# GpSimd multiplies the probabilities by the reciprocal ahead of the upper rotary half in place of behind it

**Profile.** One profiled execution on the slowest core, in us unless ns is written; L12 is line 12 of the kernel. 1 busy time (PEld: TensorE's weight loads), 2 busy tenths in 40 slices (PEclk: granted clock), 3 DMA queues, 4 the chain that ended last, 5 costly groups with the idle time before them and its releaser, 6 DMA issues.

```text
span 729.2 us, 17583 instructions
## 1 busy us (share of the span) xinstructions
PE 682.4 (94%) x5834; PEld 417.8 (57%) x5834; DVE 579.0 (79%) x1355; ACT 498.0 (68%) x1151; POOL 348.0 (48%) x568
## 2 busy tenths in 40 slices
PE   6998599999999999999999999999889999999994
PEld 3455366667667667666676676766534444444442
DVE  5778788788897897887887887888678878888863
ACT  4668567566666666777787787787756766767671
POOL 2047356556556555546466465464413343342421
PEclk9958999999999999999999999999999999999998
DMA  8968144533433434325415415515122323232231
GB/s 302 327 216 281 19 120 53 130 94 79 122 86 95 115 76 111 115 47 129 131 36 137 130 36 137 130 36 130 30 45 58 72 59 86 57 72 58 72 73 47
DMA packets 121334, 75.65 MB, mean 104 GB/s; under 512 B 103504, under 2 KB 106960, under 8 KB 121296
## 3 DMA queue, kind: packets, MB, share of 16 engines
q1 hardware_dynamic: 117968, 64.71, 34.8%
q0 software_dynamic: 3328, 10.49, 4.5%
HBM read 46.03 MB, written 4.19 MB: 69 GB/s over the span
## 4 chain that ended last, share of the span: by engine, by line
PE 28%; issue 20%; POOL 19%; ACT 13%; DVE 11%; DMA 4%; SPq 3%; POOLq 1%; ACTq 0%; DVEq 0%
PE bank L671 15%; PE bank L683 7%; POOL tA L1070 5%; POOL pr_all L1101 5%; POOL qrt L1073 4%; DMA tern<-in_wo 3%; ACT pr_all L893 3%; ACT win L861 2%; POOL cs_sb L1044 2%; DVE mx L1539 2%; DVE tB L1481 2%; DVE win L1488 2%; PE bank L666 2%; PE bank L592 1%; DVE x_all L1638 1%
## 5 line engine op out<-in xcount | busy, mean ns | idle before, releaser
L592 PE MATMUL bank<-vo,win 128*128 128x512 f16 x768 | 176.2, 379 | 0.2 <-DVE win L1488 0.2
L893 ACT ACTIVATE pr_all<-bank,nm,factors 128x96 f32<-128x96 f32 x256 | 106.9, 427 | 91.2 <-DVE nm L1542 91.2
L592 PEld LDWEIGHTS bank<-vo,win 128*128 128x128 f16 x768 | 73.1, 98 | 76.6 <-DVE win L1488 0.5
L671 PE MATMUL bank<-tern,xnT 128*128 128x512 bf16 x512 | 116.1, 380 | 0.0
L1070 POOL TENSOR_TENSOR tA<-tA,tB 128x256 f32<-128x256 f32 x64 | 49.7, 777 | 131.5 <-DVE tB L1481 131.5
L1488 DVE TENSOR_TENSOR win<-bank,win 128x512 f16<-128x512 f32 x64 | 44.3, 691 | 56.5 <-ACT win L861 56.5
L671 PEld LDWEIGHTS bank<-tern,xnT 128*128 128x128 bf16 x512 | 47.5, 98 | 60.1 <-issue 7.2
L1105 POOL TENSOR_TENSOR psplit<-pr_all,psplit 128x384 f16<-128x384 f32 x64 | 58.5, 914 | 47.3 <-ACT psplit L867 47.3
L540 PE MATMUL bank<-qcs,projw 128*128 128x128 f16 x768 | 75.0, 219 | 0.0
L1673 DVE SCALAR_TENSOR_TENSOR vo<-bank,small,vo 128x512 f32<-128x512 f32 x64 | 46.5, 748 | 26.6 <-ACT vo L955 15.3
L683 PE MATMUL bank<-tern,vo 128*128 128x512 bf16 x256 | 60.1, 379 | 0.8 <-ACT vo L990 0.8
(11 more groups left out here) (248 smaller groups left out, 1597.5 us busy)
## 6 DMA issues: line engine op xcount, KB each, us to landing
stage<-in_gate SPq DMA_DIRECT2D x16, 512.0 KB, 4.0
stage<-in_val SPq DMA_DIRECT2D x16, 512.0 KB, 4.7
stage<-in_outw SPq DMA_DIRECT2D x16, 512.0 KB, 5.5
tern<-in_wo SPq DMA_DIRECT2D x1, 4096.0 KB, 22.2
vo<-in_ctxT SPq DMA_DIRECT2D x3, 1024.0 KB, 9.7
stage<-in_uqT SPq DMA_DIRECT2D x1, 1536.0 KB, 15.8
vo<-in_ctxT SPq DMA_DIRECT2D x4, 256.0 KB, 5.3
pt_sb<-psplit SPq DMA_TRANSPOSE x64, 3.1
```

Of the source, the lines that this page charges most:

```text
L592: mm = nc.tensor.matmul(ps_out[:, :], ol[u % 2][:, q, j, :], vo[:, h, w, :], start=(h + w + q == 0), stop=(h == H - 1 and w == 1))
L671: mm = nc.tensor.matmul(ps[half][:, :], xqT[:, k, :], w[:, k, c * 512:(c + 1) * 512], start=False, stop=(k == KD - 1))
L893: ins = nc.scalar.activation(pr[u % 2][:, j * KW:(j + 1) * KW], ps_s[u % 2][:, j * KW:(j + 1) * KW], ACT.Exp, scale=sexp, bias=nm[u % 2][: ...
```

**Starting point.**

- median of 3 runs (lowest, highest): 732.16 us (729.83, 733.44)
- profiled execution: its time, its span: 730.98 us, 729.2 us
- busy share of TensorE, VectorE, ScalarE, GpSimd: 94%, 79%, 68%, 48%
- mean granted clock of TensorE: 0.978
- attention loop of 16 tiles: about 95 to 521 us of the span

**Computes.**

```python
q_rope = _rope(q_rope, lq)            # x1*cos - x2*sin, x1*sin + x2*cos
scores = (einsum('bhqd,bkhd->bhqk', q_nope, k_nope)
          + einsum('bhqr,bkr->bhqk', q_rope, k_rope)) * scale
scores = where(good[:, None], scores, NEG)   # a window of 9 keys for each query
attn = softmax(scores, axis=-1)
out = einsum('bhqk,bkhd->bqhd', attn, v).reshape(b, lq, H * HD) @ W_o
```

**Patch.** The function `rope_add` is split: the addition stays where it was, and the multiplication that makes the upper rotary half moves into a new function `rope_high`. In each unit GpSimd now does the addition, the multiplication of the probabilities by the reciprocal, the upper rotary half, and then the lower half of the probabilities. The first unit's upper half is made ahead of the loop, as before.

```diff
                     if W == 1:
                         nc.gpsimd.tensor_tensor(tA[:, :, :], tA[:, :, :], tB[:, :, :], ALU.add).then_inc(S["rope_sum"], 1)
+                        return
+                    wait(pool, S["sc_done"], (G - 1) * W)
+                    nc.gpsimd.tensor_tensor(qrt[g % 2][:, :, :], tA[:, :, :], tB[:, :, :], ALU.add).then_inc(S["qr_ready"], 1)
+
+                def rope_high(i, g):
+                    G = i * NG + g
+                    if W == 1:
                         pool.wait_ge(S["rope_sum"], G + 1)
                         wait(pool, S["sc_done"], G - 1)
                         nc.gpsimd.tensor_tensor(qr16[g % 2][:, 0, :, :], tA[:, :, :], pk12.unsqueeze(2).to_broadcast([P, GH // 2, P]),
                                                 ALU.mult).then_inc(S["rope_hi"], 1)
-                        return
-                    wait(pool, S["sc_done"], (G - 1) * W)
-                    nc.gpsimd.tensor_tensor(qrt[g % 2][:, :, :], tA[:, :, :], tB[:, :, :], ALU.add).then_inc(S["qr_ready"], 1)
...
                         nc.gpsimd.tensor_tensor(p3, p3, rc[u % 2][:, :].unsqueeze(2).to_broadcast([P, HU, KW]),
                                                 ALU.mult).then_inc(S["p_ready"], 1)
+                        if W == 1 and g < NG - 1:
+                            rope_high(i, g + 1)
+                        elif W == 1 and not last:
+                            rope_high(i + 1, 0)
                         if W == 1:
                             pool.wait_ge(S["p_hi"], U + 1)
...
                 rope_add(0, 0)
+                rope_high(0, 0)
                 tile(0)
```

**After the run.** New time over old: 1.0070, so slower.

The changed kernel takes 736.38 us (median of 8 runs, 735.66 to 738.20) against 731.80 us before (8 runs in the same comparison, 729.83 to 733.44). The ratio is 1.0070, with a 95% interval of 1.0058 to 1.0082: slower by 4.6 us, where 25 us had been forecast. The profiled execution has a span of 736.2 us and a mean granted clock of 0.976, about the 0.978 of before, so TensorE's clock doesn't explain the difference.

The account below looks back on a forecast made before the run. TensorE, nearly full, was taken to wait for VectorE's lower rotary half. Delays of 0.8 + 1.0 less 0.2 make 1.6 us a tile, 26 us in 16 tiles, with at most 3 or 4 us given back: 757 us, range 740 to 769.

Parts of the forecast that it names:

- The step that failed: Third and fourth unit: GpSimd's multiplication of the probabilities first makes VectorE's lower rotary half start 1.0 and 0.82 us later.
- What bounds the loop: Attention loop: TensorE's first scores matmul waits for the lower rotary half; transposed probabilities hold it only 2.4 us in 410.
- The direction: Whole kernel: the path ending last is delayed, one with slack hastened; slower by over 0.5%, chance 0.87.
- The fourth unit: GpSimd spends 0.82 us on the probabilities first, so the lower half starts 0.82 us later; counted as 0.8.
- The second unit: VectorE begins the next row maximum about 1 us after the scores, swallowing half a microsecond of delay.
- The third unit: Upper half would end near 408.2, so the lower half starts 1.0 us later, less 0.2 us VectorE can spare.
- the earlier probabilities: Attention loop: they can give back no more than the 3 or 4 us that TensorE waits for them.
- The first unit: VectorE reaches the lower half only after its statistics, so no delay was counted.
- the queues: Rival: VectorE's and TensorE's queues hold lower half and scores anyway; about 729 us; chances 0.05 faster, 0.08 within 0.5%.

**Why the prediction was wrong in size.**

The main cause of the measured outcome, slower by 4.6 us and not by 25: the lower rotary half on VectorE was blocked by the GpSimd multiplication that ran beside it, and by starting later it got out of that multiplication's way. It falls from 0.82, 0.63 and 1.02 us in the second, third and fourth unit of a tile to 0.43 us in each, which is 0.39 + 0.20 + 0.59 = 1.18 us a tile, or 19 us in 16 tiles. When a GpSimd multiplication of the same size was put beside the later lower half, it took 1.03 us again (0.92 in the first unit) and the kernel 768.38 us, 32.0 us above the changed kernel; with that multiplication in another place it stayed at 0.42 us and the kernel took 739.06 us. The 19 us are a sum of lengths and not yet a time: in the run with 768.38 us the lower halves grew by 2.30 us a tile and the units by 1.95, and at that ratio 1.18 us a tile would be worth about 16 us, which is an estimate.

The step that failed: the forecast moved the start of the lower half in the third and fourth unit by the time of GpSimd's multiplication and kept the lengths of VectorE's instructions. In the fourth unit the start did move, by 0.75 us, but the length fell by 0.59. In the third the length fell by 0.20, and even the start moved by only 0.15 us in place of 1.0, because the reciprocal ahead of it came 0.81 us sooner, 0.35 of it by VectorE's lower half of the rotary keys, which was no longer blocked either. The two units changed by -0.06 and +0.11 us, where 0.8 had been forecast for each.

What bounds the loop: the forecast said that the first matmul of the scores waits for the lower rotary half, and that the transposed probabilities hold TensorE up for very little. The second holds: these waits were 2.4 us in the 410 us looked at and are 1.7 now. The first holds for all units of the changed kernel, and for all but the second unit of the kernel before, where the next scores began 0.34 us behind the lower half and straight behind TensorE's own matmuls.

The direction: the path that ends last was delayed and one with slack hastened, hence slower. The direction came out so, though the hastened path gave back something by a way that was not counted (the third unit, below).

The fourth unit: the forecast had the lower half 0.82 us later and the unit 0.8 us longer. It starts 0.75 us later behind the first matmul of the scores, but its end moves by 0.16 us (5.41 + 1.02 = 6.43 to 6.16 + 0.43 = 6.59), and the unit grows by 0.11 us. The trace of the kernel before already showed this one instruction at 1.02 us beside the GpSimd multiplication and at 0.63 us where it overlapped it less.

The second unit: the forecast counted nothing, as VectorE would swallow a delay of half a microsecond. The lower half ends 0.49 us later; 0.20 us of this was spare beside TensorE's own matmuls, and the unit grows by 0.29 us, which the third gives back.

The third unit: a start 1.0 us later, less 0.2 us, was forecast to cost 0.8 us. The lower half starts 0.15 us later behind the first matmul of the scores (7.16 and 7.31 us), and the unit became 0.06 us shorter. Three things came together. The lower half is 0.20 us shorter. The reciprocal comes sooner behind the row maximum (5.63 - 1.95 = 3.68 us, before 6.44 - 2.38 = 4.06), mainly because the lower half of the keys ahead of it, no longer blocked by GpSimd's upper rotary half, takes 0.54 us in place of 0.89. And the row maximum itself comes 0.43 us sooner behind the scores. Of this 0.29 us is the second unit's growth, which VectorE's queue swallows as the forecast had said; the other 0.14 us a tile, about 2 us in all by this estimate, goes with the earlier rounding of the probabilities. With the rounding held back to the upper rotary half, the kernel took 744.35 us, so the earlier probabilities contribute at most 8.0 us; the forecast had allowed them 3 or 4 us, since it counted only TensorE's direct wait for them and not VectorE's place in the queue. Of the 20 us between forecast and result at least some 12 are then left, by difference, to the shorter instructions.

The first unit: no delay was counted, and there is none (6.46 and 6.47 us), since VectorE comes to the lower half late in both kernels.

That the block, and not the queues, is the main reason is seen from the other side as well: with the order before, and a memset of the same extent (which reads nothing) in place of the multiplication, the lower half takes 0.42 us beside it and the kernel 721.78 us, 9.4 us below the kernel before. Part of those 9.4 us may be that the memset is shorter than the multiplication.

The Trainium skill has the rule: the page "SBUF — State Buffer", section "Who interferes with whom", says that "A DVE instruction with two SBUF inputs contends with a GpSimd instruction that reads SBUF, not with one that only writes it", and its section "SBUF: two separate sides" that the one that comes second is stopped until the first has ended. The lower half has two SBUF inputs, and the traces agree on both points: it ends 1.10 to 1.12 us after the start of a reading GpSimd operation, whenever it began itself, and runs at 0.42 us beside the memset. The 1.10 us are those of a stop until the multiplication ends, 0.82 us after its start, if some 0.14 of the lower half's 0.42 us are done before the stop.

**What to carry to other kernels.**

Before an instruction is moved, compare all lengths that the same instruction has in the trace: if they differ, find what it runs beside on the other engine, and count the length that it will have at its new place. A constant distance from the other engine's start to this instruction's end, here 1.10 us, tells a block from slow work. In a loop whose engines each work in their own order, price an earlier result by what it lets every engine in the chain behind it begin, not only by the wait for the result itself.

**What the runs showed of the hardware.**

The block between VectorE and GpSimd works in both directions: whichever of the two starts second is held. In a second unit of the changed kernel VectorE's lower half starts first:

```profile
406.21 0.43 DVE L1477 SCALAR_TENSOR_TENSOR qrt<-qrt,tA 128x256 f16<-128x256 f16 x1 [0.79 <-POOL qrt L1080]
```

and GpSimd's subtraction for the lower half of the probabilities, which starts 0.09 us behind it, takes 1.10 us in place of the 0.91 to 0.92 that it takes without an overlap:

```profile
406.30 1.10 POOL L1113 TENSOR_TENSOR psplit<-pr_all,psplit 128x384 f16<-128x384 f32 x1
```

In all 38 units in which it starts 0.02 to 0.25 us behind the lower half, it ends 0.76 to 0.78 us after the lower half does. TensorE's wait for that result did not grow (2.4 us in 410 before, 1.7 after). And VectorE's subtraction for the mixed values, which reads one of its two inputs from PSUM, is not touched: in the kernel before it overlaps GpSimd's subtraction in 60 of 64 units, by up to 0.49 us, and takes 690 to 693 ns in all of them:

```profile
L1488 DVE TENSOR_TENSOR win<-bank,win x64: 690/692/693, 93.9 to 533.1; 128x512 f16<-128x512 f32 x64
```
